# Second phase of a three-phase attention kernel: scores and mask on 64-row tiles, output projection beside the error transpose

## The edit

The logits get two banks, one for each pair of heads. Mask and scores of pair 0 use rows 0 to 63, those of pair 1 rows 64 to 127, so the mask constant holds 256 columns and the bf16 identity is a 64 x 64 one, tiled 2 x 2. The bank that the output projection and the error transpose had (psP) is gone; both now go into the bank of the projections (psM), at columns 0 to 127 and 128 to 255, with waits for its copies. The output projection moves from the end of slot s-1 to slot s, right behind the error transpose, dw1 goes ahead of that transpose in even slots, and on ScalarE the copy SW moves behind ER.

```diff
-    psL = ps("psL", [P, NB, P])
-    psR, psP, psD, g1, g2 = (...)
-    psER = psP[:, 0:P]
+    psL = ps("psL", [P, 2, 512])
+    psR, psD, g1, g2 = (...)
+    psWO, psER = psM[:, 0:P], psM[:, P:2 * P]
...
+        def passed(s):
+            if s % 2 == 0:
+                wait_s(pe, "q", (s + 2) // 2)
+                wait_s(pe, "k", (s + 2) // 2)
+            else:
+                wait_s(pe, "v", (s + 1) // 2)
         def er(i):
-            wait_t(pe, "sw", i + 1)
+            passed(i + 1)
+            wait_t(pe, "et", i)
             nc.tensor.transpose(psER, ET[:, i % 2, :], ident[:])
...
         def scores(i):
-            nc.tensor.matmul(psL[:], identb[:], maskb[:, 1 if b == 0 else 0, :], start=True, stop=False)
             for pair in range(2):
-                for blk in range(2):
-                    nc.tensor.matmul(psL[:, 2 * pair + blk, :], QT[:, b % 2, pair, 2 * t + blk, :], KT[:, b % 2, t:t + 3 + blk:2 + blk, :], start=False, stop=True)
+                rows = slice(64 * pair, 64 * pair + 64)
+                nc.tensor.matmul(psL[:, pair, 0:T], identb[rows, :], maskb[rows, 1 if b == 0 else 0, :], start=True, stop=False)
+            for blk in range(2):
+                for pair in range(2):
+                    rows = slice(64 * pair, 64 * pair + 64)
+                    nc.tensor.matmul(psL[:, pair, blk * P:(blk + 1) * P], QT[rows, b % 2, pair, 2 * t + blk, :], KT[rows, b % 2, t:t + 3 + blk:2 + blk, :], start=False, stop=True)
...
         def zT(b):
+            wait_t(pe, "sw", 2 * b - 3)
+            wait_t(pe, "er", 2 * b - 4)
         def v(b):
+            wait_t(pe, "sw", 2 * b - 2)
+            wait_t(pe, "er", 2 * b - 3)
         def wo(i):
+            passed(i)
             wait_t(pe, "ot", i)
-            wait_t(pe, "er", i - 2)
-            nc.tensor.matmul(psER, wo_t[:], OT[:], start=True, stop=True)
+            nc.tensor.matmul(psWO, wo_t[:], OT[:], start=True, stop=True)
...
         def slot(s):                       # TensorE
             dh(s - 1)
             z1(s)
+            if s % 2 == 0: dw1(s - 1)
             er(s - 1)
+            wo(s)
+            if s % 2 == 1: dw1(s - 1)
             scores(s + 2)
-            dw1(s - 1)
             hT(s)
...
-            wo(s + 1)
...
         def er(i):                         # ScalarE
             wait_t(act, "er_ps", i)
+            if tile(i + 1):
+                wait_t(act, "wo_ps", i + 1)
         def slot(s):
-            sw(s)
             qk((s + 2) // 2)               # even slots
             tanh(s)
             er(s - 1)
+            sw(s)
             hT(s)
```

More of the change, by code:

```diff
@@ L51, in fixed_b @@
     w1f, wf = sb("w1f", [P, HID]), sb("wf", [P, 3, P])
-    maskb = sb("maskb", [P, 2, NB * P], BF16)
+    maskb = sb("maskb", [P, 2, T], BF16)
     b1col, b2col = sb("b1col", [P, NC]), sb("b2col", [P, 1])
@@ L930, in phase_b @@
     psM, psZ = ps("psM", [P, 512]), ps("psZ", [P, 512])
-    psL = ps("psL", [P, NB, P])
-    psR, psP, psD, g1, g2 = (ps(n, [P, 512]) for n in ("psR", "psP", "psD", "g1", "g2"))
+    psL = ps("psL", [P, 2, 512])
+    psR, psD, g1, g2 = (ps(n, [P, 512]) for n in ("psR", "psD", "g1", "g2"))
     banks.close()
-    psER = psP[:, 0:P]
+    psWO, psER = psM[:, 0:P], psM[:, P:2 * P]
     psPred, psPV = psZ[:, 0:P], psD[:, 0:P]
@@ L1061, in scores @@
             wait_t(pe, "exp", i - 1)
-            nc.tensor.matmul(psL[:], identb[:], maskb[:, 1 if b == 0 else 0, :], start=True, stop=False, skip_group_check=True)
             for pair in range(2):
-                for blk in range(2):
-                    mm = nc.tensor.matmul(psL[:, 2 * pair + blk, :], QT[:, b % 2, pair, 2 * t + blk, :], KT[:, b % 2, t:t + 3 + blk:2 + blk, :],
+                rows = slice(64 * pair, 64 * pair + 64)
+                nc.tensor.matmul(psL[:, pair, 0:T], identb[rows, :], maskb[rows, 1 if b == 0 else 0, :], start=True, stop=False, skip_group_check=True)
+            for blk in range(2):
+                for pair in range(2):
+                    rows = slice(64 * pair, 64 * pair + 64)
+                    mm = nc.tensor.matmul(psL[:, pair, blk * P:(blk + 1) * P], QT[rows, b % 2, pair, 2 * t + blk, :], KT[rows, b % 2, t:t + 3 + blk:2 + blk, :],
                                           start=False, stop=True, skip_group_check=True)
@@ L1092, in pt @@
             wait_t(pe, "hT", i - 1)
+            if i == 0:
+                pe.wait_ge(A["ot"], 2 * B)
             for n in range(NB):
@@ L1145, in wo @@
         def wo(i):
+            passed(i)
             wait_t(pe, "ot", i)
-            wait_t(pe, "er", i - 2)
-            if i == 0:
-                pe.wait_ge(A["ot"], 2 * B)
-            nc.tensor.matmul(psER, wo_t[:], OT[:], start=True, stop=True, skip_group_check=True).then_inc(S["wo_ps"], 1)
+            nc.tensor.matmul(psWO, wo_t[:], OT[:], start=True, stop=True, skip_group_check=True).then_inc(S["wo_ps"], 1)
         def slot(s):
@@ L1156, in slot @@
                 z1(s)
+            if tile(s - 1) and s % 2 == 0:
+                dw1(s - 1)
             if tile(s - 1):
                 er(s - 1)
+            if tile(s):
+                wo(s)
+            if tile(s - 1) and s % 2 == 1:
+                dw1(s - 1)
             if tile(s + 2):
                 scores(s + 2)
-            if tile(s - 1):
-                dw1(s - 1)
             if tile(s):
@@ L1178, in slot @@
                 v((s + 2) // 2)
-            if tile(s + 1):
-                wo(s + 1)
         yield from steps(slot)
@@ L1207, in sw @@
             wait_t(act, "swb", i - 4)
-            nc.scalar.activation(SW[:, b % 2, t * P:(t + 1) * P], psER, ACT.Copy).then_inc(S["sw"], 1)
+            nc.scalar.activation(SW[:, b % 2, t * P:(t + 1) * P], psWO, ACT.Copy).then_inc(S["sw"], 1)
         def qk(b):
@@ L1241, in exps @@
             for n in (2 * half, 2 * half + 1):
-                e = nc.scalar.activation(PR[:, i % 2, n, :], psL[:, n, :], ACT.Exp, bias=mx[:, i % 2, n:n + 1], accum_out=sm[:, i % 2, n:n + 1])
+                e = nc.scalar.activation(PR[:, i % 2, n, :], psL[:, n // 2, P * (n % 2):P * (n % 2) + P], ACT.Exp, bias=mx[:, i % 2, n:n + 1], accum_out=sm[:, i % 2, n:n + 1])
             if half == 1:
@@ L1265, in slot @@
         def slot(s):
-            if tile(s):
-                sw(s)
             if s % 2 == 0 and seg((s + 2) // 2):
@@ L1355, in row_max @@
             wait_t(dve, "exp", i - 2)
-            nc.vector.reduce_max(mx[:, i % 2, :], psL[:], AX.X).then_inc(S["max"], 1)
+            nc.vector.reduce_max(mx[:, i % 2, :].rearrange("q (a n) -> q a n", a=2), psL[:, :, 0:T].rearrange("q a (n k) -> q a n k", n=2), AX.X).then_inc(S["max"], 1)
             wait_t(dve, "max", i)
@@ L1825, in window_masks @@
     even, odd, memory = np.concatenate([own, past], 1), np.concatenate([past, own], 1), np.concatenate([own, none], 1)
-    return np.stack([np.concatenate([even, odd, even, odd], 1), np.concatenate([memory, odd, memory, odd], 1)], axis=1).astype(mybir.dt.np(BF16))
+    return np.stack([np.concatenate([even, odd], 1), np.concatenate([memory, odd], 1)], axis=1).astype(mybir.dt.np(BF16))
 JOIN_B = {12: 1, 13: 1, 14: 1, 15: 1, 16: 1, 17: 1, 18: 1, 19: 1, 34: 1, 36: 3, 37: 2}
@@ L1901 @@
         "W_rT": f["W_r"].T, "W_kT": f["W_k"].T, "W_vT": f["W_v"].T, "mu": np.stack([f["mu_r"], f["mu_k"]], axis=1),
-        "ident": np.eye(P, dtype=np.float32), "identb": np.eye(P).astype(mybir.dt.np(BF16)), "cosT": cosT, "sinT": sinT,
+        "ident": np.eye(P, dtype=np.float32), "identb": np.tile(np.eye(PM), (2, 2)).astype(mybir.dt.np(BF16)), "cosT": cosT, "sinT": sinT,
         "ones16": np.ones((2, NP * T), np.float16), "maskb": window_masks(),
```

## The program it belongs to

```python
pm = jnp.broadcast_to(mem[None], (B, NUM_PM, D))          # 64 memory tokens
x_in = jnp.concatenate([pm, x], axis=1)
# _swa: 4 heads of 32, causal window of 64 tokens
mask = (j <= i) & (j > i - WINDOW)
logits = jnp.einsum('bhqd,bhkd->bhqk', q, k) / np.sqrt(dh)
logits = jnp.where(mask, logits, NEG)
attn = jax.nn.softmax(logits, axis=-1)
out_swa = einsum('bhqk,bhkd->bhqd', attn, v) ... @ wo.T
# one step on the MLP, summed over all tokens
pred = silu(k_flat @ w1.T + b1) @ w2.T + b2
loss = 0.5 * jnp.sum((pred - v_flat) ** 2)
```

## Baseline

| | us |
|---|---|
| median of three runs | 1497.44 (1496.16 to 1498.78) |
| profiled execution, its own time | 1496.58 |
| span in its profile | 1494.8 |
| TensorE matmul busy in it | 1361.5 (91%) |
| VectorE busy | 1139.0 (76%) |
| ScalarE busy | 913.8 (61%) |

### One profiled run, no edit

One profiled execution on the slowest core, in us unless ns is written; L12 is line 12 of the kernel. 1 busy time (PEld: TensorE's weight loads), 2 busy tenths in 40 slices (PEclk: granted clock), 3 DMA queues, 4 the chain that ended last, 5 costly groups with the idle time before them and its releaser, 6 DMA issues.

```text
span 1494.8 us, 32951 instructions
## 1 busy us (share of the span) xinstructions
PE 1361.5 (91%) x10627; PEld 909.5 (61%) x10690; DVE 1139.0 (76%) x2898; ACT 913.8 (61%) x2490; POOL 448.9 (30%) x753
## 2 busy tenths in 40 slices
PE   4689999999999999876899999999999999999997
PEld 3345555555555555544566666666666665788885
DVE  5778888888888888842677777777777776678886
ACT  2267777777777777763465555655555554555553
POOL 4334555555555555322010000000000000132332
PEclk8679999999999999998999999999999999999998
DMA  2222222333332332200010010100000001122221
GB/s 73 70 64 54 77 77 71 81 94 96 78 77 77 77 77 74 70 13 19 18 33 23 22 45 23 33 22 22 23 24 31 22 15 33 54 86 83 85 83 35
DMA packets 101966, 79.78 MB, mean 53 GB/s; under 512 B 13780, under 2 KB 94996, under 8 KB 101796
## 3 DMA queue, kind: packets, MB, share of 16 engines
q1 hardware_dynamic: 100948, 77.51, 19.1%
q10 hardware_dynamic: 848, 0.15, 0.1%
HBM read 49.83 MB, written 27.79 MB: 52 GB/s over the span
## 4 chain that ended last, share of the span: by engine, by line
PE 66%; DVE 11%; issue 7%; POOL 3%; ACT 2%; SPq 2%; DMA 1%; DVEq 0%; POOLq 0%; ACTq 0%
DVE a_MX L632 6%; PE b_psL L1065 5%; PE b_psZ L1101 4%; PE b_psD L1040 4%; PE a_psV L295 4%; PE b_g L1087 4%; PE b_psZ L1050 4%; PE d_psO L1601 4%; PE b_g L1074 4%; PE d_psH L1593 3%; PE a_psS L268 3%; PE b_psM L1130 2%; PE b_psR L1094 2%; PE a_psE L281 2%; PE b_psR L1080 2%
## 5 line engine op out<-in xcount | busy, mean ns | idle before, releaser
L632 DVE TENSOR_REDUCE a_MX<-a_psS 128x4 f32<-128x1024 f32 x256 | 313.0, 1223 | 57.0 <-PE a_psS L268 54.9
L493 ACT ACTIVATE a_PT<-a_psE 128x512 f32<-128x512 f32 x512 | 278.2, 599 | 73.2 <-PE a_psE L281 69.6
L295 PE MATMUL a_psV<-a_PT,a_VX 128*32 128x256 f32 x2048 | 139.4, 390 | 0.5 <-ACT a_PT L493 0.5
L268 PE MATMUL a_psS<-a_KS,a_QS 48*128 48x256 f16 x1024 | 104.0, 282 | 38.6 <-DVE a_MX L632 36.2
L1461 POOL TENSOR_TENSOR b_SWB<-b_b2col,b_SW 128x128 f32<-128x128 f32 x65 | 26.1, 401 | 316.1 <-ACT b_SW L1208 316.1
L1236 ACT ACTIVATE b_HT<-b_psR 128x512 f32<-128x512 f32 x65 | 38.8, 597 | 121.0 <-PE b_psR L1080 121.0
L1334 DVE SCALAR_TENSOR_TENSOR b_DZ<-b_U,b_psD 128x512 f32<-128x512 f32 x65 | 44.7, 688 | 80.6 <-PE b_psD L1040 79.1
L281 PE MATMUL a_psE<-a_QS,a_KS 50*128 50x256 bf16 x1024 | 100.0, 272 | 5.2 <-ACT a_PT L493 4.4
L268 PEld LDWEIGHTS a_psS<-a_KS,a_QS 48*128 48x128 bf16 x1024 | 30.2, 95 | 118.4 <-issue 57.8
L1242 ACT ACTIVATE b_PR<-b_psL,b_mx 128x128 f32<-128x128 f32 x260 | 92.3, 365 | 6.4 <-DVE b_mx L1358 6.4
L1065 PE MATMUL b_psL<-b_KT,b_QT 128*128 128x128 f32 x520 | 69.3, 277 | 22.5 <-issue 18.6
(11 more groups left out here) (275 smaller groups left out, 3443.6 us busy)
## 6 DMA issues: line engine op xcount, KB each, us to landing
a_KS<-kparts SPq DMA_DIRECT2D x64, 192.0 KB
a_QS<-qparts SPq DMA_DIRECT2D x128, 96.0 KB
qparts<-a_QP SPq DMA_DIRECT2D x64, 96.0 KB, 2.3
a_X<-x_in SPq DMA_DIRECT2D x32, 128.0 KB, 2.6
kparts<-a_KP SPq DMA_DIRECT2D x64, 64.0 KB, 2.1
x<-a_X SPq DMA_DIRECT2D x32, 128.0 KB, 2.1
b_X<-x SPq DMA_DIRECT2D x32, 128.0 KB, 2.2
zT<-b_XT SPq DMA_DIRECT2D x32, 128.0 KB, 1.7
```

Of the source, the lines that this page charges most:

```text
L268: mm = nc.tensor.matmul(psS[:, s, t, :], QS[rows, b % UK, p, t * P:(t + 1) * P], KS[rows, b % UK, p, :], start=True, stop=True)
L295: mm = nc.tensor.matmul(psV[32 * h:32 * h + 32, 0:T], VX[:, b % UV, kt, at:at + 32], PT[:, gg, kt, h, :], start=(gg == 0 and kt == 0), sto ...
L493: nc.scalar.activation(PT[:, g % 2, :, h + s, :], psE[s][:], ACT.Exp).then_inc(S["exp"], 1)
L632: nc.vector.reduce_max(MX[:, b % 2, :].rearrange("q (s n) -> q s n", s=2)[:, :, 2 * p:2 * p + 2], psS[:], AX.X).then_inc(S["max"], 1)
```

## Expected

TensorE was taken to set the pace of the second phase. Scores 26 us, mask 4 and the stall 10 make 40, less 5 for tanh and h2: 35 us net, forecast 1462 us, range 1444 to 1482.

## Measured

| | before | after |
|---|---|---|
| median, us | 1497.78 (1496.16 to 1498.78) | 1470.43 (1469.76 to 1472.1) |
| profiled execution, us | 1496.58 | 1471.01 |
| its span, us | 1494.8 | 1469.2 |
| two tiles (one token segment), chain of waits | 16.92 | 16.01 |
| TensorE busy, 1000 to 1160 us | 152.18 of 160 | 158.87 of 160 |

A forecast was written before the change was run, and what follows sets the result against it.

The forecast's parts named there:

- What bounds the kernel: Second phase: TensorE sets the pace, so time taken from its queue between two error transposes shortens the span, about 65 tiles.
- Scores at 0.4 us and mask at 0.1 us a tile: TensorE, second phase: dropping zero rows and pairing passes saves 26 us in scores and 4 us in the mask.
- The stand ahead of the scores, 10 us through dw1: Even slots: TensorE's 0.39 us stall before the scores mostly goes with dw1 ahead of the wait, 0.3 x 32 = 10 us.
- The second help named: ScalarE: SW no longer precedes the query copies, helping remove the stall before the scores; counted within the same 10 us.
- The output projection only moves: TensorE: the 0.22 us projection only changes place; its now shared bank's copies are nearly done when needed; no cost counted.
- Five us taken back for tanh and h2: Before the hidden transposes: tanh and h2 must finish with less work above them now, taking 5 us off the gain.
- The strongest way to the other side, serial weight loads: Row tiles' weight loads run serially, scores keep 1.05 us, shared-bank waits cost 0.15 us a tile: 1502 us; slower 0.06.

## Review

### Why the prediction was right, and which term of it was too large

The forecast was 1462 us, 35 us faster, in a range of 1444 to 1482; measured were 1470.4 us, 27.4 us faster. The main cause of the gain is that the two head pairs' mask and scores run at once on two row tiles of TensorE: with both over 128 rows again, and all else kept, 22 of the 27.4 us were gone. That the rows are fewer is not the cause: with both pairs on one and the same 64-row tile nothing was gained, and the kernel took 1510.6 us against 1494.0 over 128 rows. The rest is dw1 (the first layer's weight gradient) as a filler ahead of a wait, about 10 us, less about 5 us for moving the output projection into the bank of the projections. Taken in this order the parts are +4.6 us for the move alone, -9.8 for dw1 on top of it (1503.9 to 1494.0 us), -22 for the row tiles, -27 in all. Each is the difference of two neighbours in one row of kernels, so that they add up proves nothing. In the other order the row tiles gave 18 us (1503.9 to 1485.3, dw1 behind the scores in both) and dw1 about 14; with the spread of the 1485.3 (1482.6 to 1489.6) the two orders are not clearly apart.

**What bounds the kernel: right.** TensorE's queue was said to set the pace of the second phase. After the change it is busy 158.87 of 160 us there (granted clock 1.00), and each piece put back into its queue lengthened the kernel by about what its start-to-start times say.

**Scores at 0.4 us and mask at 0.1 us a tile, 30 us together: mis-sized; this is the step that failed.** The forecast took the scores from 1.05 to 0.65 us and not to half, because loads or issue might limit small passes; they did not, and from one start to the next the 1.05 are 0.89. The passes themselves gave more than was forecast: scores 0.89 us to about 0.44, mask 0.22 to 0.12, so 0.55 us a tile or 36 us. But the forecast had no term for changing the shape of the tiles. That costs 0.10 us into the 64-row shape, 0.10 out of it and 0.05 on the transposes behind, 0.25 us a tile or 16 us; these are from the kernel with both pairs on one row tile, in which nothing ran at once and only the toll was left. The difference, 0.30 us a tile, is 20 us instead of 30. The other 2 or 3 of the 22 us lie outside the block: with 128 rows the error times the second layer's weights started later in odd slots, 0.09 us for every two tiles.

The trace before already held the toll. The eight passes of the MLP's prediction start 0.98 us before the value product on its 32-column tiles, but in odd slots the same eight start only 0.90 before a full-array transpose:

```profile
1101.38 1.06 PE L1101 MATMUL b_psZ<-b_HT,b_w_t 128*128 128x128 f32 x8
1102.28 0.38 PE L1108 MATMUL b_psM<-b_ident,b_Z 128*128 128x128 f32 x2
1110.53 1.06 PE L1101 MATMUL b_psZ<-b_HT,b_w_t 128*128 128x128 f32 x8
1111.51 0.43 PE L1120 MATMUL b_psD<-b_PT,b_V 128*32 128x64 f32 x16
```

The Trainium skill, page "TensorEngine Tiling (Array Packing)", section Key Properties, says that changing the tiling mode drains TensorE, while different tiles load weights and multiply in parallel. This case's traces agree with both halves, though they show no drain as such: they show 0.10 us lost at each edge of the 64-row block, and mask and scores that halve (0.22 to 0.12, 0.89 to about 0.44) only when two row tiles are used.

**The stand ahead of the scores, 10 us through dw1: right in its cause, in its size partly by luck.** TensorE stood before the scores in even slots, waiting for the query and key copies. Putting dw1 behind the scores again cost 9.8 us with mask and scores over 128 rows and about 14 with them on row tiles. The forecast took the stand as 0.62 - 0.23 = 0.39 us and counted on 0.3 of it. But that 0.62 starts from a modelled end of the transpose, 0.16 us late; from start to start, from the transpose to the scores the trace before has 0.89 us in even slots and 0.33 in odd ones, the mask included, so the stand was 0.56. It did vanish, but about 0.19 us of it was paid back, because z1 (the first layer) to dw1 is now 0.95 us and dw1 to the next start 0.96, for 0.86 each: dw1 waits for its input dz (15.0 us over 20 even slots between 900 and 1230 us, as its weight load sees it). The two misses nearly cancel, 0.37 net against 0.3. The second help named, that on ScalarE the copy of the output projection no longer stands ahead of the query copies, did end these copies 0.38 us sooner after their projection. It gained nothing in the kernel that had the move alone: the transpose and the output projection wait for the same copies there, and 0.53 us stand empty again.

**The output projection only moves: a miss of 5 us.** With mask and scores over 128 rows and dw1 behind them, so that the move with its waits was all that was left, the kernel took 4.6 us more than before. No run divides these. The timelines put 0.06 us of every two tiles in odd slots, where dh, the error times the second layer's weights, now follows the value projection directly and takes 0.93 us to the next start instead of 0.87, and 0.04 in even slots, where the scores start 3.84 us behind the projection of queries and keys instead of 3.80. With rounding that is the 0.12 us by which the two-tile period grew, 4 us in all. That dh waits there for the error and for the attention output is likely, not shown.

**Five us taken back for tanh and h2: did not happen.** The hidden transposes were to wait longer for h2, the hidden layer's output. They waited 10.5 us for it in the whole trace before (35 times) and 1.9 us (5 times) after; in the slots looked at after the change it is ready 0.50 us ahead of them in the even one and 0.37 in the odd one. That this sum was about the same as the move's unforeseen cost is chance, and it kept the forecast closer than its terms were.

**The strongest way to the other side, serial weight loads: refuted.** It gave 1502 us. With both pairs on one row tile, where passes are serial, the kernel did take 1510.6 us; on two they overlap, the eight loads of 64 rows lasting 0.54 us in all where eight of 128 rows lasted 1.07 before.

### What to carry to other kernels

Where zeros fill half of the contraction rows, put the halves on separate row tiles and, as here, in separate banks and by turns in the queue (neither was varied here), and count on halving the passes, but charge each block for its edges: here 0.25 us, so that, by this estimate, the block must last over 0.5 us in the full array to gain at all. Read that toll from start-to-start times around any block of another shape that the kernel has already. And when a wait in an in-order queue can't be shortened, look for an instruction with other inputs to put in front of it, and check when its own inputs come.

### What the runs showed of the hardware

- A pass over 64 rows on one tile gains nothing over one over 128: two bf16 passes of 256 columns take 0.22 us either way, and eight f32 passes of 128 columns take 0.89 us over 128 rows and 0.99 on one 64-row tile, its edge included. Only a second tile halves them.
- Row tiles do overlap in f32 with two passes to a matmul: 0.54 us for eight, edge included, at a granted clock of 1.00.
- A change of tile shape costs about 0.10 us at each edge, and the first matmuls behind it more: 0.05 us for four transposes, 0.11 for the two 512-column passes of dw1 where they stood there (0.97 us for 0.86). Into the 32-column shape it was 0.08 us (0.98 for 0.90).
- At these edges the first weight load starts with its own matmul instead of ahead of it: for the hidden transposes behind the scores at 1098.44 both, where with 128 rows the load started 0.11 us ahead (1097.73 and 1097.84), for the mask at 1097.78 both, where with 128 rows its first load started 0.43 us ahead.
